# Two chained cross-attentions on one core: other PSUM banks for the scores of batches 0 and 1, two casts on another engine, other queue orders

## The chip, the cores and the metric

One NeuronCore of a Trainium2 chip runs the kernel. The metric is the device time of one execution in microseconds. Besides it stands the profile of one execution: its span runs from the first to the last instruction of the core. Engines: PE (matrix multiply), DVE (VectorE), ACT (ScalarE), POOL (GpSimd) and SP (which here only issues transfers).

## The reference

For 8 batches, with 256 query rows `x` (width 128) and 512 context rows `c` (width 64), two attentions run one behind the other:

```python
# layer 0: softmax over the queries (axis=1), then residual and layer norm
q, k, v = x@Wq + bq, c@Wk + bk, c@Wv + bv
w = softmax(q@k.T / sqrt(128), axis=queries)
h = x + w@v
y = (h - mean(h)) * rsqrt(var(h) + 1e-6) * gamma + beta
# layer 1: softmax over the context, output projection, residual
Q, K, V = y@Wq1 + bq1, c@Wk1 + bk1, c@Wv1 + bv1
out = y + (softmax(Q@K.T / sqrt(128), axis=context) @ V) @ Wo1 + bo1
```

## The kernel before

The weights are folded so that the scores come from the context itself: `W0` and `W1` are products of the query and key weights (with the bias rows), and a batch's scores are context rows times `g = W.T x`. For nearly exact fp32 products at the fp32r rate each operand is split in two. `cT_hl` holds the rounded context in its upper 64 partitions ("upper cast", `round_cT_hl`) and the remainder in its lower 64 (`low_cT`, a subtraction on POOL, L264); `cT_h1` holds the rounded context and the bias rows (`round_cT_h1`, a cast on DVE, L843). On the other side stand `g_hh` (rounded on ACT, L611, and copied into its upper half by `repeat_g0`, L663) and `g_lq` (the remainder, `low_g0` on DVE, L747). Batch 0 uses plain fp32 for its layer-0 scores (`g0_f`, L395).

One batch b passes these steps. Layer 0: `mm_g0` (PE, L382), rounding and remainder of g, `mm_s0` in two halves (PE, L411 and L412), `max0` per half (DVE, L759), `exp0` per half (ACT, L619 and L621), `invert_z0` (DVE, L766), `divide_ctx` (POOL, L273), `mm_rT` (PE, L511), `copy_rT` (DVE, L849), `mm_y` (PE, L523), `add_x`, `variance` (DVE), `invert_std` (four small POOL instructions), `norm` (half 0 on DVE, half 1 on ACT). Layer 1: `mm_ynT`, `copy_ynT` (ACT), `mm_g1`, `round_g1`, `low_g1` (DVE, L752), `repeat_g1` (DVE, L853), `mm_s1` (L445), `max1`, `exp1`, `mm_w1T`, `mm_r1T`, `mm_out`, `write_out`, and the store by SP. POOL also makes the residual terms (`residual1`).

All orders are written out by hand. Each engine runs one loop over an index i and in every turn calls the steps of several batches, which are then at different stages; `if_batch` drops what lies outside 0 to 7. An engine runs its instructions strictly in that order, and semaphores make it wait for others. So a step that waits holds up everything behind it on its engine.

PSUM has eight banks: `S0` takes two (four chunks of 128 context rows by 256 queries), `S1` two, `WT` two (bank4 and bank5, which also hold `RT` and `Y`), and bank6 and bank7 hold g, the transposed y and the output. In the kernel before all batches' layer-0 scores lie in `S0`, so `mm_s0` of a batch waits until `exp0` of the batch before has read that half (L388).

Once per kernel there are preparations for layer 1: `prepare_products` (PE, L362 and L363), `scale_weights` (DVE, L731 and L732), `prepare_values`, `prepare_bias`, `scale_bias`, `copy_weights` (ACT, L597 and L598), `shift_bc` (POOL, L334: beta plus the output bias, spread over the partitions) and `add_bias_rows` (DVE, L741 and L742, which needs `shift_bc`). Below, "batch b" is counted from 0, and a name such as max0(4,1) means step `max0` of batch 4, half 1.

The first loads are issued one by one on SP: for each group of batches the score operands (`xT`, `ctxT`) and the value operands (`ctx`, `x`), with the packed weights between them; transposed context of batch 0 goes out from ACT.

Of the kernel before, what the change touches and what calls it, by code (L numbers as in the profile page):

```python
# [59 lines left out]
LOADS = [(0, 1), (1, 2), (2, 3), (3, 4), (4, 6), (6, 8)]  # L60


def build(nc, xT, xr, ctxT, ctx, packA, packB, wv0, residual, out):
    es = ExitStack()
    with es:
# [90 lines left out]
        pwarm = S0[:, 2]  # L156

# [34 lines left out]
        g0_mm, g0_h, g0_l, g0_ready = sem("g0_mm"), sem("g0_h"), sem("g0_l"), sem("g0_ready")  # L192
        s0_mm, nmax0_ready, w0_ready = two("s0_mm"), two("nmax0_ready"), two("w0_ready")
# [23 lines left out]
        def _(sp):  # L217
# [38 lines left out]
        def _(pool):  # L256
# [69 lines left out]
            for i in range(-4, B + 5):  # L326
# [5 lines left out]
                if i == 1:  # L332
                    pool.wait_ge(res_in, 16)
                    pool.tensor_tensor(shift_bc[:, :], res_sb[:, 1], res_sb[:, 2], ALU.add).then_inc(shift_bc_ready, 1)  # L334
                if i == 2:
                    cast_cT_h1(5)
                if i == 3:
                    cast_cT_hl(5)

        @block.tensor  # L340
        def _(pe):
# [16 lines left out]
            def prepare_products():  # L358
                pe.wait_ge(pb_in, 16)
# [26 lines left out]
            def mm_s0(b, h):  # L386
                if b >= 1:
                    pe.wait_ge(w0_ready[h], b)  # L388
                if b < FP:
                    pe.wait_ge(g0_f_ready, b + 1)  # L390
                    pe.wait_ge(cT_in[load_of(b)], 16)
                    if b == 0:
                        pe.wait_ge(bias_rows, 1)
                    for c in range(2 * h, 2 * h + 2):
                        last = t.matmul(S0[:, c], ctxT_sb[:, b * M + c * P:b * M + (c + 1) * P], g0_f[:, :], start=True, stop=True)  # L395
                    last.then_inc(s0_mm[h], 1)
# [6 lines left out]
                pe.wait_ge(cT_ready, b + 1)  # L403
                if b < EARLY:
                    pe.wait_ge(cT_ra, b)
# [28 lines left out]
            def mm_s1(b, n):  # L434
                pe.wait_ge(g1_ready, b + 1)
                if b == 0:
                    pe.wait_ge(prep_act, 3)
                    pe.wait_ge(prep_dve, ADDED)
                if b < FP:
                    pe.wait_ge(cT_ready, b + 1)  # L440
# [106 lines left out]
            for i in range(-1, B + 5):  # L547
# [16 lines left out]
                if i == 2:  # L564
                    prepare_products()
# [10 lines left out]
                if_batch(mm_w1T, i - 5, 1)  # L576
                if i == 3:
# [9 lines left out]
        def _(act):  # L587
# [99 lines left out]
            for i in range(-3, B + 4):  # L687
                if_batch(norm, i - 2, 1)
                if i == 2:
                    copy_weights()  # L690
                if_batch(round_g0, i + 3)
                if i == -2:
                    round_cT_hl(1)
                    repeat_g0(1)
                if_batch(copy_r1T, i - 5)
# [255 lines left out]
```

## Time and profile before

| what | us |
|---|---|
| three runs | 77.3, 78.06, 81.17 |
| their median | 78.06 |
| the profiled execution, its own time | 78.09 |
| its span | 76.2 |
| outside the span | 1.89 |
| granted TensorE clock, mean | 1.000 |

The page lists busy time by engine, the chain that ended last and the costliest groups of instructions; the trace lists every instruction with its start, its length and what ended the idle time ahead of it. The timeline is read by engine: an instruction without a bracket at its end followed the one before it at once. Neighbours on one engine overlap a little at the ends, so the distance from start to start is what one costs its queue, and the length is what its reader waits for.

### The profile page before, as it was taken

To read this page: it belongs to the slowest core of one execution; us is meant where nothing else is said; L and a number is where in the kernel's file an instruction comes from. 1 tells how busy PE (TensorE), PEld (TensorE's weight loads), DVE (VectorE), ACT (ScalarE), POOL (GpSimd) and SP (SyncE) were. 2 spreads that over 40 slices of the span, in tenths; PEclk is the share of its full clock that TensorE was granted. 3 is DMA by queue.
4 is the path that set the end of the run, shared out by engine and by line. 5 is a ranking of instruction groups with operands and counts; after the bars stand their busy time and mean duration, and the time that the engine had idled before them with its cause. 6 is when DMAs were issued, how large, how long until landed. Compare 5 with 4: busy or idle time off the path is not lost.

```text
span 76.2 us, 1721 instructions
## 1 busy us (share of the span) xinstructions
PE 70.7 (93%) x434; PEld 51.7 (68%) x434; DVE 60.8 (80%) x180; ACT 55.7 (73%) x161; POOL 43.7 (57%) x84
## 2 busy tenths in 40 slices
PE   4999789999989969999999999999999989999970
PEld 3757474978758638688569947856976758486940
DVE  4456868599988899999968995976988988797640
ACT  3316899999999967999995987475278694939420
POOL 5938339386998949967964745652830890510200
DMA  0798889999934040000000020020002020100222
GB/s 11 241 256 243 223 245 311 181 266 182 322 101 131 0 138 4 0 0 0 0 0 9 0 69 0 0 69 4 0 14 63 0 73 0 46 23 0 77 69 69
DMA packets 5943, 6.55 MB, mean 86 GB/s; under 512 B 621, under 2 KB 4526, under 8 KB 5934
## 3 DMA queue, kind: packets, MB, share of 16 engines
q1 hardware_dynamic: 5550, 5.72, 28.5%
q0 software_dynamic: 160, 0.52, 2.3%
q10 hardware_dynamic: 224, 0.20, 0.8%
q8 instruction: 4, 0.07, 0.4%
q14 instruction: 5, 0.04, 0.2%
HBM read 5.39 MB, written 1.05 MB: 85 GB/s over the span
## 4 chain that ended last, share of the span: by engine, by line
PE 66%; ACT 16%; DVE 8%; issue 6%; DVEq 0%; ACTq 0%
PE WT L459 10%; PE WT L511 10%; PE bank L477 8%; PE S L445 5%; PE S L446 5%; PE S L347 4%; PE bank L432 4%; ACT w L621 4%; ACT w L619 4%; PE bank L535 4%; ACT g_hh L611 3%; PE bank L382 3%; PE WT L523 3%; ACT cT_hl L659 3%; DVE nmax L759 3%
## 5 line engine op out<-in xcount | busy, mean ns | idle before, releaser
L511 PE MATMUL WT<-w,ctxz 128*65 128x256 f32 x64 | 15.3, 381 | 0.0
L511 PEld LDWEIGHTS WT<-w,ctxz 128*65 128x65 f32 x64 | 8.4, 137 | 5.2 <-issue 1.2
L759 DVE TENSOR_REDUCE nmax<-S 128x2 f32<-128x512 f32 x16 | 10.9, 682 | 1.0 <-PE S L412 0.8
L273 POOL TENSOR_TENSOR ctxz<-ctx_sb,rz 128x130 f32<-128x130 f32 x16 | 7.2, 449 | 7.4 <-DVE rz L766 7.2
L639 ACT ACTIVATE w<-S,nmax 128x512 f32<-128x512 f32 x16 | 11.0, 687 | 0.2 <-DVE nmax L792 0.2
L792 DVE TENSOR_REDUCE nmax<-S 128x1 f32<-128x512 f32 x16 | 10.8, 677 | 0.2 <-PE S L446 0.2
L264 POOL TENSOR_TENSOR cT_hl<-ctxT_sb,cT_h 64x512 fp32r<-64x512 f32 x8 | 10.1, 1264 | 1.6 <-DVE cT_h L843 1.6
L646 ACT ACTIVATE w1T<-WT 128x512 f32<-128x512 f32 x8 | 4.8, 597 | 8.3 <-PE WT L459 8.3
L302 POOL TENSOR_TENSOR x1b<-x1g,bias_bc 128x256 f32<-128x256 f32 x8 | 5.8, 726 | 7.8 <-DVE o_sb L815 7.5
L459 PE MATMUL WT<-ident,w 128*128 128x128 f32 x64 | 9.7, 276 | 0.0
L411 PE MATMUL S<-g_hh,cT_hl 128*128 128x256 f32 x28 | 8.7, 332 | 1.0 <-ACT w L621 0.7
L459 PEld LDWEIGHTS WT<-ident,w 128*128 128x128 f32 x64 | 7.5, 140 | 3.1 <-issue 1.8
L619 ACT ACTIVATE w<-S,nmax 128x256 f32<-128x256 f32 x16 | 7.5, 471 | 0.5 <-DVE nmax L759 0.2
L445 PE MATMUL S<-cT_hl,g_hh 128*128 128x512 f32 x16 | 7.8, 489 | 0.0
L621 ACT ACTIVATE w<-S,nmax 128x256 f32<-128x256 f32 x16 | 7.5, 470 | 0.0
L412 PE MATMUL S<-g_lq,cT_h 97*128 97x256 f32 x28 | 7.3, 282 | 0.0
L411 PEld LDWEIGHTS S<-g_hh,cT_hl 128*128 128x128 f32 x28 | 5.3, 190 | 2.3 <-ACT w L621 1.9
L477 PE MATMUL bank<-w1T,ctx_sb 128*64 128x256 f32 x48 | 6.5, 391 | 0.3 <-issue 0.3
L446 PE MATMUL S<-cT_h,g_lq 97*128 97x512 f32 x16 | 6.4, 398 | 0.0
L283 POOL TENSOR_SCALAR var_eps<-mv 128x2 f32<-128x2 f32 x8 | 1.6, 197 | 7.9 <-DVE mv L777 7.8
L805 DVE COPY w1T<-WT 128x512 f32<-128x512 f32 x8 | 5.4, 677 | 0.8 <-PE WT L459 0.8
L298 POOL TENSOR_TENSOR x1g<-yn,res_sb 128x256 f32<-128x256 f32 x8 | 5.9, 735 | 0.0
(99 smaller groups left out, 165.0 us busy)
## 6 DMA issues: line engine op xcount, KB each, us to landing
out<-o_sb SPq DMA_DIRECT2D x7, 128.0 KB, 1.8
ctx_sb<-in_ctx SPq DMA_DIRECT2D x4, 130.0 KB, 4.0
ctx_sb<-in_ctx SPq DMA_DIRECT2D x2, 260.0 KB, 8.8
xT_sb<-in_xT SPq DMA_DIRECT2D x4, 128.0 KB, 3.6
x_sb<-in_xr SPq DMA_DIRECT2D x4, 128.0 KB, 4.0
xT_sb<-in_xT SPq DMA_DIRECT2D x2, 256.0 KB, 6.8
ctxT_sb<-in_ctxT SPq DMA_DIRECT2D x2, 256.0 KB, 7.8
x_sb<-in_xr SPq DMA_DIRECT2D x2, 256.0 KB, 8.9
```

The costliest lines, as they stand in the source:

```text
L264: pool.tensor_tensor(cT_hl[0:L, b], ctxT_sb[0:L, b * M:(b + 1) * M], cT_h1[0:L, b].bitcast(F32), ALU.subtract).then_inc(cT_ready, 1)
L411: t.matmul(S0[:, c], cT_hl[:, b, c * P:(c + 1) * P], g0_hh[:, b % 2], start=True, stop=False)
L445: t.matmul(S1[:, n], g1_hh[:, b % 2, n * P:(n + 1) * P], cT_hl[:, b], start=True, stop=False)
L446: t.matmul(S1[:, n], g1_lq[:, b % 2, n * P:(n + 1) * P], cT_h1[:, b], start=False, stop=True).then_inc(s1_mm[n], 1)
L459: last = t.transpose(WT[:, n, c], w1[:, b % 2, n, c * P:(c + 1) * P], ident[:, :])
L477: last = t.matmul((R1T_5 if b == 5 else R1T)[half], ctx_sb[:, b, c, 0:L], w1T[:, b % 2, c], start=(c < 2), stop=(c >= 2))
L511: last = t.matmul(RT, ctxz[:, b % 2, c], w0[:, b % 2, c], start=(c == 0), stop=(c == NM - 1))
L619: a.activation(w0[:, b % 2, 2 * h], S0[:, 2 * h], ACT.Exp, bias=nmax0[:, b % 2, 2 * h:2 * h + 1], accum_out=z0[:, b % 2, 2 * h:2 * h + 1])
L621: a.activation(w0[:, b % 2, 2 * h + 1], S0[:, 2 * h + 1], ACT.Exp, bias=nmax0[:, b % 2, 2 * h + 1:2 * h + 2], accum_out=z0[:, b % 2, 2 * h ...
L639: a.activation(w1[:, b % 2, n], S1[:, n], ACT.Exp, bias=nmax1[:, b % 2, n:n + 1], accum_out=z1[:, b % 2, n:n + 1]).then_inc(w1_ready[n], 1)
L759: v.tensor_reduce(nmax0[:, b % 2, 2 * h:2 * h + 2], S0[:, 2 * h:2 * h + 2], AX.X, ALU.max, negate=True).then_inc(nmax0_ready[h], 1)
L792: v.tensor_reduce(nmax1[:, b % 2, n:n + 1], S1[:, n], AX.X, ALU.max, negate=True).then_inc(nmax1_ready[n], 1)
```

## The change

- The scores of batch 0 go to four banks (both `S0` banks, bank4 and bank5), one chunk in each, and those of batch 1 to the two `S1` banks. Each chunk of batch 0 has its own semaphore, maximum (`max0_0`, 128x256) and exponential (`exp0_0`). `mm_s0` of batch 1 no longer waits for the exponentials of batch 0; `mm_s0` of batch 2 waits for those of batch 0.
- The upper casts of batches 2 and 3 move from ACT to DVE. The one of batch 1 stands ahead of the rounding of g of batch 1 on ACT.
- The loads are split (batches 4 and 5 apart) and issued in another order.
- `low_cT(1)` comes ahead of `low_cT(0)` on POOL; `shift_bc` on POOL moves from turn 1 to turn 3, behind `low_cT(5)`.
- `prepare_products` moves to the end of turn 2 on PE, with a wait for the exponentials of batch 1, whose scores lie where it writes; `scale_weights` moves from turn 3 to turn 4 on DVE, `add_bias_rows` within turn 5 from behind `low_g1` to ahead of `low_g0`, `copy_weights` from turn 2 to turn 3 on ACT. `norm` of half 0 on DVE stands ahead of `variance` and `copy_rT` from batch 1 on.

The core of the diff:

```diff
-LOADS = [(0, 1), (1, 2), (2, 3), (3, 4), (4, 6), (6, 8)]
+LOADS = [(0, 1), (1, 2), (2, 3), (3, 4), (4, 5), (5, 6), (6, 8)]
...
+        S0_0 = [S0A[:, 0:T], bank4[:, 0:T], S0B[:, 0:T], bank5[:, 0:T]]
+        S0_1 = [S1[:, c // 2, (c % 2) * T:(c % 2 + 1) * T] for c in range(NM)]
...
             load_scores(1)
-            load_values(0)
             load_scores(2)
+            load_context(0)
             sp.dma_start(wv0_sb[:, :], wv0).then_inc(small_in, 16)
-            load_values(1)
+            load_scores(3)
+            load_context(1)
+            load_x(0)
             sp.dma_start(pb[:, :], packB).then_inc(pb_in, 16)
-            load_scores(3)
+            load_scores(4)
...
-            for i in range(-4, B + 5):
+            low_cT(1)
+            low_cT(0)
+            for i in range(0, B + 5):
                 if_batch(divide_ctx, i, 0)
                 if_batch(invert_std, i - 2)
                 if_batch(divide_ctx, i, 1)
                 if_batch(residual1, i - 4)
                 if_batch(low_cT, i + 2)
-                if i == 1:
+                if i == 3:
                     pool.wait_ge(res_in, 16)
                     pool.tensor_tensor(shift_bc[:, :], res_sb[:, 1], res_sb[:, 2], ALU.add).then_inc(shift_bc_ready, 1)
...
             def prepare_products():
+                pe.wait_ge(w0_ready[1], 2)
...
             def mm_s0(b, h):
-                if b >= 1:
+                if b == 2:
+                    pe.wait_ge(w0_ready[0], 1)
+                    pe.wait_ge(w0_ready[1], 1)
+                if b >= 3:
                     pe.wait_ge(w0_ready[h], b)
...
-                if i == 2:
-                    prepare_products()
...
                 if_batch(mm_w1T, i - 5, 1)
+                if i == 2:
+                    prepare_products()
...
-                if 2 <= i + 4 < EARLY:
-                    round_cT_hl(i + 4)
+                if i == 0:
+                    round_cT_hl(4)
...
             for i in range(-1, B + 6):
                 if_batch(repeat_g1, i - 6)
+                if i > 5:
+                    if_batch(norm, i - 5, 0)
                 if_batch(variance, i - 4)
...
+                if i in (2, 3):
+                    round_cT_hl(i)
...
+                if i == 5:
+                    add_bias_rows()
                 if i > 1:
                     if_batch(low_g0, i)
                 if i == 4:
                     round_cT_h1(5)
-                if i == 3:
+                if i == 4:
                     scale_weights()
...
                 if_batch(low_g1, i - 5)
-                if i == 5:
-                    add_bias_rows()
```

How the instructions stand on the engines (the rows of the kernel after carry its own line numbers). First ACT behind its rounding of g of batch 0, before: `cT_hl<-ctxT_sb` is the upper cast, `g_hh<-bank` the rounding of g, `g_hh<-g_hh` the repeat, `w<-S` an exponential.

```order
L611 ACTIVATE g_hh<-bank,bg_high,high_g 97x256 [waits g0_mm]
L659 ACTIVATE cT_hl<-ctxT_sb 64x512 [waits cT_in1]
L663 ACTIVATE g_hh<-g_hh 64x256 [waits g0_l]
L619 ACTIVATE w,z<-S,nmax 128x256 [waits nmax0_ready_0]
L621 ACTIVATE w,z<-S,nmax 128x256
L619 ACTIVATE w,z<-S,nmax 128x256 [waits nmax0_ready_1]
L621 ACTIVATE w,z<-S,nmax 128x256
L659 ACTIVATE cT_hl<-ctxT_sb 64x512 [waits cT_in2]
L611 ACTIVATE g_hh<-bank,bg_high,high_g 97x256 [waits s0_mm_1,s0_mm_0,g0_mm]
L619 ACTIVATE w,z<-S,nmax 128x256 [waits nmax0_ready_0]
```

The same place after:

```order
L696 ACTIVATE cT_hl<-ctxT_sb 64x512 [waits cT_in1]
L640 ACTIVATE g_hh<-bank,bg_high,high_g 97x256 [waits g0_mm]
L657 ACTIVATE w,z<-S,nmax 128x256 [waits nmax0_first_0]
L700 ACTIVATE g_hh<-g_hh 64x256 [waits g0_l]
L657 ACTIVATE w,z<-WT,nmax 128x256 [waits nmax0_ready_0]
L657 ACTIVATE w,z<-S,nmax 128x256 [waits nmax0_first_1]
L657 ACTIVATE w,z<-WT,nmax 128x256 [waits nmax0_ready_1]
L640 ACTIVATE g_hh<-bank,bg_high,high_g 97x256 [waits s0_mm_1,s0_mm_0,g0_mm]
L648 ACTIVATE w,z<-S,nmax 128x256 [waits nmax0_ready_0]
```

The cast of batch 1 stands ahead of the rounding now, the repeat lies between the first two exponentials of batch 0, and the cast of batch 2 is gone from ACT.

DVE in its turn 5, from the maxima of batch 4 half 0 to the copy of g_hh of layer 1, before; `bias_bc<-S,shift_bc` is `add_bias_rows`, `g_lq<-bank` waiting for `g0_h` is `low_g0(5)`, and the one waiting for `g1_h` is `low_g1(0)`:

```order
L759 TENSOR_REDUCE nmax<-S 128x2 [waits w0_ready_0,s0_mm_0]
L766 RECIPROCAL rz<-z 128x2 [waits ctxz_ready_1,w0_ready_1]
L747 SCALAR_TENSOR_TENSOR g_lq<-bank,bg,g_hh 97x256 [waits g0_h]
L759 TENSOR_REDUCE nmax<-S 128x2 [waits w0_ready_1,s0_mm_1]
L786 TENSOR_TENSOR y<-WT,x_sb 128x256 [waits yn_ready_0,yn_ready_1,xr_in2,y_mm]
L766 RECIPROCAL rz<-z 128x2 [waits ctxz_ready_0,w0_ready_0]
L752 SCALAR_TENSOR_TENSOR g_lq<-bank,bg,g_hh 97x256 [waits g1_h]
L741 TENSOR_TENSOR bias_bc<-S,shift_bc 64x128 [waits shift_bc_ready]
L742 TENSOR_TENSOR bias_bc<-S,shift_bc 64x128
L853 CAST g_hh<-g_hh 64x256 [waits g1_l]
```

And after:

```order
L806 TENSOR_REDUCE nmax<-S 128x2 [waits w0_ready_0,s0_mm_0]
L820 RECIPROCAL rz<-z 128x2 [waits ctxz_ready_1,w0_ready_1]
L787 TENSOR_TENSOR bias_bc<-S,shift_bc 64x128 [waits shift_bc_ready]
L788 TENSOR_TENSOR bias_bc<-S,shift_bc 64x128
L793 SCALAR_TENSOR_TENSOR g_lq<-bank,bg,g_hh 97x256 [waits g0_h]
L806 TENSOR_REDUCE nmax<-S 128x2 [waits w0_ready_1,s0_mm_1]
L840 TENSOR_TENSOR y<-WT,x_sb 128x256 [waits yn_ready_0,yn_ready_1,xr_in2,y_mm]
L820 RECIPROCAL rz<-z 128x2 [waits ctxz_ready_0,w0_ready_0]
L798 SCALAR_TENSOR_TENSOR g_lq<-bank,bg,g_hh 97x256 [waits g1_h]
L907 CAST g_hh<-g_hh 64x256 [waits g1_l]
```

The two additions of `add_bias_rows`, with their wait for `shift_bc`, stand two rows behind the start of this piece and ahead of `low_g0(5)` instead of behind `low_g1(0)`.

POOL before, from `low_cT(3)` to the second half of `divide_ctx(2)`; `shift_bc<-res_sb` is the addition that DVE waits for there:

```order
L264 TENSOR_TENSOR cT_hl<-ctxT_sb,cT_h 64x512 [waits cT_in3,cT_r1]
L334 TENSOR_TENSOR shift_bc<-res_sb 128x128 [waits res_in]
L273 TENSOR_TENSOR ctxz<-ctx_sb,rz 128x130 [waits c_in2,rT_mm_0,rz0_ready_0]
```

After, from the second half of `divide_ctx(3)` (`ctxz<-ctx_sb` waiting for `rz0_ready_1`) on:

```order
L292 TENSOR_TENSOR ctxz<-ctx_sb,rz 128x130 [waits c_in3,rT_mm_1,rz0_ready_1]
L283 TENSOR_TENSOR cT_hl<-ctxT_sb,cT_h 64x512 [waits cT_in5,cT_r1]
L355 TENSOR_TENSOR shift_bc<-res_sb 128x128 [waits res_in]
L334 DMA cT_hl<-in_ctxT 64x1024
```

`shift_bc` now stands behind the division that waits for `invert_z0(3,1)` of DVE, and behind `low_cT(5)`.

## Rows read from the trace of the kernel before

**Rows 1.** The page, part 1: busy time, share of the span, instructions.
```profile
PE 70.7 (93%) x434; PEld 51.7 (68%) x434; DVE 60.8 (80%) x180; ACT 55.7 (73%) x161; POOL 43.7 (57%) x84
```

**Rows 2.** Chain that ended last: start us, us, what; where PE takes over, and its end.
```profile
28.58 0.44 PE bank L425 x2
...
73.80 0.35 DVE o_sb L825
```

**Rows 3.** PE timeline: start us, busy us, engine, line, shapes, [idle before <-releaser].
```profile
6.56 2.11 PE L395 MATMUL S<-g_f,ctxT_sb 65*128 65x256 f32 x8
...
13.19 0.35 PE L411 MATMUL S<-g_hh,cT_hl 128*128 128x256 f32 x1 [0.16 <-ACT g_hh L663]
...
17.75 0.60 PE L382 MATMUL bank<-xT_sb,W 128*97 128x256 f32 x2
...
32.91 0.36 PE L411 MATMUL S<-g_hh,cT_hl 128*128 128x256 f32 x1
```

**Rows 4.** ACT timeline, same columns.
```profile
9.93 0.48 ACT L621 ACTIVATE w<-S,nmax 128x256 f32<-128x256 f32 x1
...
10.52 0.63 ACT L659 ACTIVATE cT_hl<-ctxT_sb 64x512 fp32r<-64x512 f32 x1
...
11.64 0.46 ACT L619 ACTIVATE w<-S,nmax 128x256 f32<-128x256 f32 x1
...
12.68 0.41 ACT L663 ACTIVATE g_hh<-g_hh 64x256 fp32r<-64x256 f32 x1
...
18.52 0.56 ACT L611 ACTIVATE g_hh<-bank,bg_high,high_g 97x256 fp32r<-97x256 f32 x1
...
29.34 0.47 ACT L619 ACTIVATE w<-S,nmax 128x256 f32<-128x256 f32 x1
...
32.28 0.41 ACT L663 ACTIVATE g_hh<-g_hh 64x256 fp32r<-64x256 f32 x1
```

**Rows 5.** DVE timeline, same columns.
```profile
5.93 1.07 DVE L843 CAST cT_h<-ctxT_sb 64x512 fp32r<-64x512 f32 x1 [0.61 <-DMA ctxT_sb<-in_ctxT]
...
8.71 0.69 DVE L759 TENSOR_REDUCE nmax<-S 128x2 f32<-128x512 f32 x1 [0.17 <-PE S L395]
...
9.71 0.40 DVE L843 CAST cT_h<-ctxT_sb 64x512 fp32r<-64x512 f32 x1
...
13.17 0.41 DVE L849 COPY rT<-WT 65x256 f32<-65x256 f32 x1
...
15.82 0.15 DVE L731 TENSOR_TENSOR bq1b<-S,pb 128x1 f32<-128x1 f32 x1
...
16.11 0.68 DVE L759 TENSOR_REDUCE nmax<-S 128x2 f32<-128x512 f32 x1
...
19.12 0.48 DVE L747 SCALAR_TENSOR_TENSOR g_lq<-bank,bg,g_hh 97x256 fp32r<-97x256 f32 x1
...
23.37 0.15 DVE L766 RECIPROCAL rz<-z 128x2 f32<-128x2 f32 x1
...
23.86 0.48 DVE L747 SCALAR_TENSOR_TENSOR g_lq<-bank,bg,g_hh 97x256 fp32r<-97x256 f32 x1 [0.35 <-ACT g_hh L611]
...
26.02 0.29 DVE L741 TENSOR_TENSOR bias_bc<-S,shift_bc 64x128 f32<-64x128 f32 x1
...
26.67 0.41 DVE L853 CAST g_hh<-g_hh 64x256 fp32r<-64x256 f32 x1
...
28.44 0.68 DVE L759 TENSOR_REDUCE nmax<-S 128x2 f32<-128x512 f32 x1
```

**Rows 6.** POOL timeline, same columns.
```profile
5.47 1.26 POOL L264 TENSOR_TENSOR cT_hl<-ctxT_sb,cT_h 64x512 fp32r<-64x512 f32 x1 [1.21 <-DVE cT_h L843]
...
16.39 0.44 POOL L334 TENSOR_TENSOR shift_bc<-res_sb 128x128 f32<-128x128 f32 x1
...
24.29 0.40 POOL L273 TENSOR_TENSOR ctxz<-ctx_sb,rz 128x130 f32<-128x130 f32 x1
...
25.86 0.62 POOL L315 DMA_DIRECT2D cT_hl<-in_ctxT  x1
```

More of the change, by code:

```diff
@@ L386, in mm_s0 @@
             def mm_s0(b, h):
-                if b >= 1:
+                if b == 2:
+                    pe.wait_ge(w0_ready[0], 1)
+                    pe.wait_ge(w0_ready[1], 1)
+                if b >= 3:
                     pe.wait_ge(w0_ready[h], b)
-                if b < FP:
+                if b == 0:
                     pe.wait_ge(g0_f_ready, b + 1)
                     pe.wait_ge(cT_in[load_of(b)], 16)
[L392 to L396, printed above, removed]
+                    pe.wait_ge(bias_rows, 1)
+                    for c, done in ((2 * h, s0_first[h]), (2 * h + 1, s0_mm[h])):
+                        t.matmul(s0_chunk(0, c), ctxT_sb[:, c * P:(c + 1) * P], g0_f[:, :], start=True, stop=True).then_inc(done, 1)
                     return
@@ L402, in mm_s0 @@
                     pe.wait_ge(bias_rows_late, 2)
-                pe.wait_ge(cT_ready, b + 1)
+                pe.wait_ge(cT_ready, 1 if b == 1 else b + 1)
+                if b in (2, 3):
+                    pe.wait_ge(cT_r, b)
+                elif b < EARLY:
+                    pe.wait_ge(cT_ra, b if b == 1 else b - 2)
                 if b < EARLY:
-                    pe.wait_ge(cT_ra, b)
                     pe.wait_ge(cT_r1, b + 1)
@@ L436, in mm_s1 @@
                 if b == 0:
+                    pe.wait_ge(prep_dve, PREPARED)
+                if b == 0 and n == 0:
                     pe.wait_ge(prep_act, 3)
@@ L758, in max0, with max0_0 @@
                     dve.wait_ge(w0_ready[h], b - 1)
-                v.tensor_reduce(nmax0[:, b % 2, 2 * h:2 * h + 2], S0[:, 2 * h:2 * h + 2], AX.X, ALU.max,
+                scores = S1[:, h].rearrange("p (c t) -> p c t", c=2) if b == 1 else S0[:, 2 * h:2 * h + 2]
+                v.tensor_reduce(nmax0[:, b % 2, 2 * h:2 * h + 2], scores, AX.X, ALU.max,
                                 negate=True).then_inc(nmax0_ready[h], 1)
+            def max0_0(h, second):
+                c = 2 * h + second
+                dve.wait_ge((s0_first[h], s0_mm[h])[second], 1)
+                v.tensor_reduce(nmax0[:, 0, c:c + 1], s0_chunk(0, c), AX.X, ALU.max,
+                                negate=True).then_inc((nmax0_first[h], nmax0_ready[h])[second], 1)
             def invert_z0(b, h):
@@ L869, in _ @@
                 if_batch(copy_rT, i - 3)
-                if_batch(norm, i - 5, 0)
+                if i == 5:
+                    norm(0, 0)
                 if_batch(invert_z1, i - 7)
-                if_batch(max0, i - 1, 0)
+                if i in (2, 3):
+                    round_cT_hl(i)
+                if i == 2:
+                    invert_z0(0, 1)
+                if i > 1:
+                    if_batch(max0, i - 1, 0)
                 if_batch(copy_w1T, i - 7)
-                if_batch(invert_z0, i - 2, 1)
+                if i > 2:
+                    if_batch(invert_z0, i - 2, 1)
                 if_batch(max1, i - 6, 1)
@@ L886, in _ @@
                     write_out(5)
-                if_batch(max0, i - 1, 1)
+                if i > 1:
+                    if_batch(max0, i - 1, 1)
                 if i == -1:
```

66 lines of the change are left out of this document (49 added, 17 removed).

## The prediction

> **What bounds the kernel now.** I read the page's first part, then the chain of waits, then the timelines of the four compute engines from the start to about 36 us. PE is busy 93% of the span, DVE 80%, ACT 73%, POOL 57% [rows 1]. But that is a mean over two stages. The chain stands on PE from the transposes at 28.58 without leaving it until DVE's last output at 73.80 [rows 2]: in that stage only PE's own work counts, and the change leaves that work as it is. Ahead of 28.58 the batches are still filling the pipeline, ACT, DVE and PE take turns on the chain, and PE waits now and then. So the whole change is worth what it does to the moment from which PE runs unbroken, and the reader should follow one number through the start: by how much each engine is earlier or later than before at the same instruction.
>
> The last place where PE depends closely on others is the first half of the scores of batch 6. PE starts them at 32.91 [rows 3]; the copy of g_hh that they need runs on ACT from 32.28 for 0.41 [rows 4], so it is there at 32.69. The slack is 0.22 us. If ACT is later by more than that, PE and the end are later by the rest.
>
> **The front of the pipeline (gain).** Chunk 3 of batch 0's scores reaches DVE at 8.71 [rows 5]; the eight fp32 passes take 2.11 from 6.56 [rows 3], a quarter of that is 0.53 a chunk. Counting back three chunks, chunk 0 is there at 7.1 to 7.3; I take 7.3. The maximum over 128x256 is not in the trace: 0.69 for 128x512 [rows 5] bounds it above, 0.41 for a copy of 65x256 out of PSUM below [rows 5]; I take 0.41, the nearest in width. The first exponential starts at 7.74 and holds ACT for 0.59 where something else follows (9.93 to 10.52 [rows 4]); then the repeat 0.41, which with a hand-over of 0.03 puts exponential 1 at 8.77, exponentials 2 and 3 each 0.45 on (a pair and what follows takes 1.04, from 11.64 to 12.68 [rows 4], less 0.59), and ACT is free at 10.26. The exponentials of batch 0 end 0.26 earlier than before (10.52 [rows 4]) and the cast of 0.63 that stood there is gone.
>
> Then the maxima of batch 1 half 0 start at about 10.36 behind the reciprocal, end at 11.05, the exponentials start at 11.08, the repeat for batch 2 at 12.12, and PE starts the scores of batch 2 at 12.56 against 13.19 [rows 3], 0.63 earlier. From there to g of batch 4 PE runs the same instructions in another order, dense: 13.19 to 17.75 is 4.56 [rows 3]. So g of batch 4 starts at 17.12 and is done 0.60 later. Before, its rounding on ACT began at 18.52 [rows 4], held by a cast; now it begins at 17.75, and `low_g0(4)` on DVE, 19.12 before [rows 5], comes at 18.35: gain 0.77.
>
> The other edits of the front cost or give nothing by themselves. Batch 1's scores no longer wait for batch 0's exponentials, but then they wait for the same ACT to make the next ones, as counted above. The two casts on DVE (0.40 each by the one at 9.71 [rows 5]) lie where DVE waited for ACT. The loads in another order matter only where an instruction waits for one, which in these rows is the cast at 5.93, waiting for `ctxT` of batch 1 [rows 5]; that load keeps its place in the queue, behind three others. If a later load were late, the cover would be gone by its own delay.
>
> **DVE's turns 4 and 5 (the loss).** `scale_weights` now stands between `low_g0(4)` and `max0(3,1)`: 0.29, from 15.82 to 16.11 [rows 5]. So the reciprocal `invert_z0(3,1)`, 23.37 before, comes 0.48 earlier, at 22.89. Right behind it DVE now wants `shift_bc` from POOL for `add_bias_rows`. POOL makes it behind `divide_ctx(3,1)`, which needs that very reciprocal, and behind `low_cT(5)`. The wait cannot be shorter than that chain: the reciprocal itself 0.15 [rows 5], a hand-over of 0.05, division and subtraction 1.57 (24.29 to 25.86 [rows 6]), the addition 0.44 [rows 6], a hand-over of 0.03. DVE goes on at 25.13, having stood idle for about 2.2 us. Before, `shift_bc` was made at 16.39 [rows 6], long ahead, and DVE did not wait for it.
>
> Queued behind the wait on DVE are `low_g0(5)`, `max0(4,1)`, `add_x(2)`, the next reciprocal, `low_g1(0)` and its repeat, and PE and ACT wait for them. The two additions take 0.65 (26.02 to 26.67 [rows 5]), so `low_g0(5)` starts at 25.78 against 23.86 [rows 5]: 1.92 later. From there to the repeat of layer 1 before were 2.81 (23.86 to 26.67), in which the two additions stood; they are done already, so 2.16 is left; how much of that was waiting for ACT, which a late DVE no longer does, the rows do not split; I take 2.0 and keep 0.16 either way for the range. The repeat starts at 27.78 against 26.67, 1.11 later. From there to `max0(5,0)` the same five steps as before take 1.77 (26.67 to 28.44 [rows 5]), `norm` merely ahead of `variance`. `max0(5,0)` comes at 29.55 and ends at 30.23, so the exponentials of batch 5 start on ACT at 30.26 against 29.34 [rows 4], 0.92 later: before, they had 0.2 in hand over DVE. From there to the repeat for batch 6 ACT was dense before, 2.94 (29.34 to 32.28 [rows 4]). The repeat starts at 33.20, ends at 33.61, and PE starts the scores of batch 6 at 33.64 against 32.91: **0.73 later**. From there PE's unbroken work carries this to the end.
>
> **The sum.** The profiled execution took 78.09, 1.89 more than its span, and the median of the three runs is 78.06, so no correction is due: 78.09 + 0.73 = 78.8 us. The unknowns: the 128x256 maximum at half of 0.69 gives 0.07 back, at 0.69 it takes 0.28 more; chunk 0 at 7.1 gives 0.2; the dense stretches may be off by 0.3 in either direction. That leaves 78.2 to 79.5 for this case by itself.
>
> **Rivals.** (a) The front gain survives. PE's work ahead of 32.91 is done earlier by some 0.8, and if the 2.94 of ACT contains slack, or ACT takes batch 5 up sooner, PE waits for less. For it: PE is the engine of the chain from 28.58. Against it: the slack of 0.22 at the scores of batch 6. Without the wait for `shift_bc` at all, the gain of 0.48 at the reciprocal would grow to at most about 1.2, as DVE's 0.35 of waiting at 23.86 [rows 5] is ACT's to shorten; so this case ends between 76.9 and 78.1, around 77.4. Chance 0.25.
>
> (b) The casts on DVE run into POOL, and the front loses. The cast at 5.93 took 1.07 while POOL's subtraction ran from 5.47 for 1.26 [rows 5, 6], where the one at 9.71 took 0.40: 0.67 more. DVE has four casts now between the scores of batch 0 and the turn of batch 4, and POOL's divisions and subtractions run beside them. If two on the path are hit, 1.3 is added to the forecast: 80.1. The point from which it decides is the waiting that DVE has in hand ahead of `low_g0` in each turn, some 0.35 [rows 5]. Against it: the divisions wait for reciprocals queued on DVE itself, so most overlaps are short, and the cast for batch 1 now comes ahead of the subtraction that lengthened it. Chance 0.12.
>
> The Trainium skill, SBUF — State Buffer, section "Who interferes with whom", states that a cast of VectorE in its two-port mode and a GpSimd instruction take one shared pair of ports, the later of them blocked until the first is done. By that rule a cast that starts just behind a subtraction would lose nearly the whole 1.26, and case (b) would reach 80.1 with a single such meeting on the path. The trace agrees roughly with it: the cast at 5.93 ended at 7.00, soon after the subtraction ended at 6.73 [rows 5, 6].
>
> (c) The change does not do what it says: another bank, or more semaphores, brings a wait of its own, or the loads come too late for a batch. No row speaks for it; 0.08, spread evenly about 78.1.
>
> The forecast keeps 0.55.
>
> **How the numbers follow.** A measurement of this kernel tells about 2% from no change, that is 1.56 us: below 76.5 or above 79.62. The forecast's own span of 78.2 to 79.5 lies within, with a tail of one in ten above it: 0.055 slower. Case (a) ends below 76.5 in one of six, 0.04. Case (b) is slower in two of three, 0.08. Of (c) a little on both sides, 0.015 each. Together faster 0.05, slower 0.15, same 0.80. The range reaches into (a) as far as 77.2 and into (b) as far as 79.9.
>
> **What would show it.** In the new profile: DVE idle for about 2.2 us ahead of the first addition of `add_bias_rows`, ended by POOL's `shift_bc`; the scores of batch 2 starting near 12.6 and `low_g0(4)` near 18.4; `max0(5,0)` near 29.6; PE waiting for about 0.5 for the ACT repeat ahead of the scores of batch 6, at 33.6. The forecast is wrong if that idle is below 1.5 us, if ACT's exponentials of batch 5 start by 29.4 all the same, or if PE is unbroken from an earlier moment than before, with the end then below 78. Case (b) shows as DVE casts of about 1 us with POOL busy beside them.

## The result and the profile after

The changed kernel takes 80.49 us (median of four runs, 80.0 to 80.8) against 77.76 for the kernel before on the same chip: a ratio of 1.0366, with a 95% interval of 1.0267 to 1.0464. It is slower, by more than the forecast of 78.8 and beyond its range, which ended at 79.9. The profiled execution took 80.28, its span 78.4, 2.2 longer than the span before. Some executions run in a slower state, with a lower granted clock (0.958 instead of 1.000 in two of the four of e4 below, its profiled one among them), and the ratios leave these out.

Page of the kernel after, part 1, busy time by engine (compare [rows 1]):

```profile
PE 70.6 (90%) x434; PEld 51.0 (65%) x434; DVE 62.3 (79%) x184; ACT 54.4 (69%) x159; POOL 43.1 (55%) x84
```

PE's busy share fell from 93% to 90%. PE, ACT and POOL have no more work than before; DVE is busy 1.5 us longer (60.8 before), and a single cast that took 1.04 longer is the largest part of it, as read below. The rest of what was added is waiting. The chain that ended last says where (compare [rows 2]; columns: start us, us on the chain, what; "issue" is time on the chain for which the profile shows no wait):

```profile
17.72 0.57 ACT g_hh L640
...
18.72 0.18 DVE cT_h L897
...
19.01 1.07 issue
...
21.90 0.23 DVE mv L831 x2
...
22.21 0.19 POOL var_eps L302
...
23.74 0.40 POOL ctxz L292
...
24.32 1.02 issue
25.34 0.45 POOL shift_bc L355
...
26.47 0.48 DVE g_lq L793
...
33.83 0.73 issue
...
34.55 0.35 DVE yn L888
...
35.43 0.41 DVE rT L903
...
35.97 0.63 PE WT L488 x4
...
76.00 0.35 DVE o_sb L879
```

Read it downwards: a cast on DVE with 1.07 of nothing behind its start, `variance` (mv), POOL's `invert_std`, division, subtraction and `shift_bc`, DVE's `low_g0(5)`, and then a stretch on DVE that ends with the repeat of g of layer 1 (a cast; the 0.73 of "issue" at 33.83 lies inside it), `norm` and `copy_rT`, which releases PE at 35.97. Before, the chain stood on PE from 28.58 [rows 2]. The last output comes at 76.00 instead of 73.80.

PE timeline of the kernel after (compare [rows 3]; start us, us, engine, line, shapes, idle before and its releaser):

```profile
12.53 0.36 PE L438 MATMUL S<-g_hh,cT_hl 128*128 128x256 f32 x1 [0.70 <-DVE cT_h L897]
...
17.09 0.59 PE L404 MATMUL bank<-xT_sb,W 128*97 128x256 f32 x2
...
34.57 0.36 PE L438 MATMUL S<-g_hh,cT_hl 128*128 128x256 f32 x1 [0.66 <-ACT g_hh L700]
...
35.97 0.63 PE L488 MATMUL WT<-ident,w 128*128 128x128 f32 x4 [0.25 <-DVE rT L903]
```

The row at 35.97 is `mm_w1T(0,0)`, the transposes of half 0 of batch 0's weights in layer 1; they write where `copy_rT(4)` reads, so they wait for it. Below, "the transposes" are these.

PE is 0.66 ahead at the scores of batch 2 and at g of batch 4, and 1.66 behind at the scores of batch 6. DVE timeline of the same kernel (compare [rows 5]), same columns:

```profile
18.32 0.48 DVE L793 SCALAR_TENSOR_TENSOR g_lq<-bank,bg,g_hh 97x256 fp32r<-97x256 f32 x1 [0.27 <-ACT g_hh L640]
18.72 1.44 DVE L897 CAST cT_h<-ctxT_sb 64x512 fp32r<-64x512 f32 x1
...
23.39 0.15 DVE L820 RECIPROCAL rz<-z 128x2 f32<-128x2 f32 x1
...
25.82 0.29 DVE L787 TENSOR_TENSOR bias_bc<-S,shift_bc 64x128 f32<-64x128 f32 x1 [2.28 <-POOL shift_bc L355]
...
26.47 0.48 DVE L793 SCALAR_TENSOR_TENSOR g_lq<-bank,bg,g_hh 97x256 fp32r<-97x256 f32 x1
...
28.37 0.29 DVE L907 CAST g_hh<-g_hh 64x256 fp32r<-64x256 f32 x1
...
29.88 0.68 DVE L806 TENSOR_REDUCE nmax<-S 128x2 f32<-128x512 f32 x1
...
33.63 0.89 DVE L907 CAST g_hh<-g_hh 64x256 fp32r<-64x256 f32 x1
34.55 0.35 DVE L888 TENSOR_SCALAR yn<-y,mv,rstd 128x128 f32<-128x128 f32 x1
...
35.43 0.40 DVE L903 COPY rT<-WT 65x256 f32<-65x256 f32 x1
```

The wait for `shift_bc` is there: 2.28. So is something not counted: the cast of batch 5 took 1.44, where its like takes 0.40 [rows 5]. ACT (compare [rows 4]) and POOL (compare [rows 6]) of the same kernel:

```profile
26.98 0.41 ACT L700 ACTIVATE g_hh<-g_hh 64x256 fp32r<-64x256 f32 x1 [1.62 <-DVE g_lq L793]
...
30.59 0.47 ACT L648 ACTIVATE w<-S,nmax 128x256 f32<-128x256 f32 x1 [0.29 <-DVE nmax L806]
...
33.43 0.41 ACT L700 ACTIVATE g_hh<-g_hh 64x256 fp32r<-64x256 f32 x1
```

```profile
16.81 0.19 POOL L302 TENSOR_SCALAR var_eps<-mv 128x2 f32<-128x2 f32 x1 [0.43 <-DVE mv L831]
...
18.61 1.27 POOL L283 TENSOR_TENSOR cT_hl<-ctxT_sb,cT_h 64x512 fp32r<-64x512 f32 x1
...
23.59 0.19 POOL L308 TENSOR_TENSOR shift<-nmean,rstd 128x2 f32<-128x2 f32 x1
23.74 0.40 POOL L292 TENSOR_TENSOR ctxz<-ctx_sb,rz 128x130 f32<-128x130 f32 x1
...
32.41 0.72 POOL L321 TENSOR_TENSOR x1b<-x1g,bias_bc 128x256 f32<-128x256 f32 x1
33.10 1.27 POOL L283 TENSOR_TENSOR cT_hl<-ctxT_sb,cT_h 64x512 fp32r<-64x512 f32 x1
```

POOL's subtraction `low_cT(4)` began at 18.61, 0.11 ahead of the cast, and ran to 19.88; the cast ended at 20.16. Rows of the kernel before, from the timelines of DVE (the cast of batch 5, and the repeat of layer 1 for batch 1), POOL (`invert_std` of batch 0, the subtractions for batches 4 and 6) and PE (the transposes), show the opposite order for the cast of batch 5:

```profile
19.52 0.44 DVE L843 CAST cT_h<-ctxT_sb 64x512 fp32r<-64x512 f32 x1
...
32.19 0.58 DVE L853 CAST g_hh<-g_hh 64x256 fp32r<-64x256 f32 x1
```

```profile
18.21 0.19 POOL L283 TENSOR_SCALAR var_eps<-mv 128x2 f32<-128x2 f32 x1 [0.44 <-DVE mv L777]
...
20.18 1.26 POOL L264 TENSOR_TENSOR cT_hl<-ctxT_sb,cT_h 64x512 fp32r<-64x512 f32 x1
...
31.35 1.27 POOL L264 TENSOR_TENSOR cT_hl<-ctxT_sb,cT_h 64x512 fp32r<-64x512 f32 x1
```

```profile
33.97 0.30 PE L459 MATMUL WT<-ident,w 128*128 128x128 f32 x1
```

There the cast came 0.66 ahead of the subtraction. With the change DVE's cast came 0.80 earlier, but POOL's turn 1.4 to 1.57 earlier (`invert_std` 18.21 to 16.81, `low_cT(4)` 20.18 to 18.61), so POOL got there first.

A second meeting stands further on. The repeat of layer 1 for batch 1 began at 33.63, inside `low_cT(6)` (33.10 to 34.37), and took 0.89, where the one at 28.37 took 0.29. Before it met that subtraction nearer to its end (32.19, with 32.62 as the end) and took 0.58. So 0.31 more was lost there, on the chain, ahead of `norm` and `copy_rT(4)`.

At 34.57 the row names ACT's repeat as the releaser, but that repeat ended at 33.84, 0.73 ahead. POOL's `low_cT(6)` ended at 34.37, 0.20 ahead; the scores of batch 6 need it too. It stood behind `residual1` (32.41 and the row before), which stood behind a division and `invert_std` of batch 2, waiting for DVE. The experiments test these readings, save for the second meeting, which none of them takes away by itself.

### The profile page after: what moved, and what is told of

Same layout as the page of the kernel before. It is cut to its first block, busy times and chain, and to the rows that moved or that the text cites. A ratio compares the mean times of both kernels' runs of the same rounds, so it can differ in the third digit from the quotient of the medians.

```text
span 78.4 us, 1727 instructions
## 1 busy us (share of the span) xinstructions
PE 70.6 (90%) x434; PEld 51.0 (65%) x434; DVE 62.3 (79%) x184; ACT 54.4 (69%) x159; POOL 43.1 (55%) x84
## 3 DMA queue, kind: packets, MB, share of 16 engines
HBM read 5.39 MB, written 1.05 MB: 82 GB/s over the span
## 4 chain that ended last, share of the span: by engine, by line
PE 57%; DVE 20%; issue 10%; ACT 6%; POOL 3%; DVEq 0%; POOLq 0%; ACTq 0%
PE WT L540 9%; PE WT L488 7%; PE bank L506 5%; PE S L474 4%; PE S L368 4%; DVE nmax L806 4%; PE S L475 4%; PE bank L404 3%; PE bank L459 3%; PE bank L564 3%; PE WT L552 3%; DVE g_lq L798 2%; PE S L438 2%; DVE stats L828 2%; PE S L439 2%
## 5 line engine op out<-in xcount | busy, mean ns | idle before, releaser
L806 DVE TENSOR_REDUCE nmax<-S 128x2 f32<-128x512 f32 x14 | 9.5, 681 | 0.8 <-PE S L439 0.7
L648 ACT ACTIVATE w<-S,nmax 128x256 f32<-128x256 f32 x14 | 6.6, 472 | 2.5 <-DVE nmax L806 2.4
L650 ACT ACTIVATE w<-S,nmax 128x256 f32<-128x256 f32 x14 | 6.6, 469 | 0.0
```

The source lines that it names most:

```text
L806: v.tensor_reduce(nmax0[:, b % 2, 2 * h:2 * h + 2], scores, AX.X, ALU.max, negate=True).then_inc(nmax0_ready[h], 1)
```

## The experiments

Theory: three things make the kernel slow, the wait for `shift_bc`, the cast that meets POOL's subtraction, and two orders (`residual1` ahead of `low_cT` on POOL, `norm` ahead of `copy_rT` on DVE) that a late DVE turns into waits of PE. Rivals: the front itself (other banks, more semaphores, casts on DVE), or the loads.

**e1, `shift_bc` made early.** On POOL, in the changed kernel:

```diff
-                if i == 3:
+                if i == 1:
                     pool.wait_ge(res_in, 16)
```

> The kernel after, with POOL's shift_bc back in turn 1. Theory A (the wait of DVE for shift_bc, 2.28 us in the kernel after, is most of the loss): the wait is gone, low_g0(5) starts near 24.2 instead of 26.47, and the time falls by 1.5 to 2.2 us, to a ratio of 0.99 to 1.015 against the kernel before. Theory B (the cast of 1.44 us beside POOL's subtraction is most of it, and the wait only fills time that DVE would idle anyway): the wait goes, but ACT or PE is waited for in its place; the time falls by less than 0.7 us, ratio above 1.025.

78.44 us (ten runs, three at 77.4 and seven from 78.4 to 79.0), ratio 1.0036 (0.9981 to 1.0091). DVE no longer waits there, and the scores of batch 6 start at 32.70. By the medians the wait is worth 2.05 us of the 2.7 lost, by the ratios about 2.6. The cast of batch 5 still took 1.50.

**e2, the cast of batch 5 later.** On DVE, in the changed kernel:

```diff
-                if i == 4:
-                    round_cT_h1(5)
                 if i == 4:
                     scale_weights()
...
                     if_batch(max0, i - 1, 1)
+                if i == 4:
+                    round_cT_h1(5)
```

> The kernel after, with the cast of batch 5 into cT_h1 behind max0(3,1) on DVE, when POOL's subtraction for batch 4 should be over. Theory A: the cast takes 0.40 to 0.45 instead of 1.44, but the wait for shift_bc stays at about 2.2 us, the reciprocal ahead of it comes about 1.0 earlier, and the time falls by 0.5 to 1.0 us; ratio 1.02 to 1.03. Theory B: the time falls by 1.0 to 1.8 us, ratio 1.01 to 1.02.

79.43 us (79.32 to 79.6), ratio 1.0237 (1.0196 to 1.0278). Its DVE timeline:

```profile
19.80 0.54 DVE L897 CAST cT_h<-ctxT_sb 64x512 fp32r<-64x512 f32 x1
...
22.68 0.15 DVE L820 RECIPROCAL rz<-z 128x2 f32<-128x2 f32 x1
...
25.12 0.29 DVE L787 TENSOR_TENSOR bias_bc<-S,shift_bc 64x128 f32<-64x128 f32 x1 [2.28 <-POOL shift_bc L355]
```

The reciprocal comes 0.71 earlier, the end of the stall 0.70 earlier, the whole 1.06. The stall keeps its 2.28, so the time that the cast gives back is not lost in it. The cast now starts inside the subtraction (18.80 to 20.06) and ends at 20.34, 0.28 behind its end.

**e3, both.** The edits of e1 and e2 together.

> The kernel after, with both edits: shift_bc in turn 1 and the cast behind max0(3,1). If the two losses stand one behind the other on DVE (theory A with the cast as a second part), their gains add up: 2.5 to 3.3 us below the kernel after, ratio 0.97 to 0.99, faster than both kernels. If one hides the other (theory B), no lower than the better of the two single edits by more than 0.3 us.

77.41 us (77.17 to 77.92), ratio 0.9987 (0.9957 to 1.0017). 3.08 less than the changed kernel, where e1 and e2 alone give 2.05 and 1.06 by the medians. The profiles say the same without the start, which varies: from `low_g0(4)` to the scores of batch 6 the changed kernel takes 16.25 (18.32 to 34.57), e1 14.17 (from 18.53), e2 15.37 (from 18.51) and e3 13.32 (from 18.15). That is 2.08 and 0.88 less, and 2.93 with both: the two losses add. The kernel before takes 13.79 (19.12 to 32.91), so the two causes carry the whole loss against it. The clear gain over it that was expected did not come in the times: e3's profiled execution has the transposes 1.11 ahead of the kernel before (32.86 against 33.97), but the profiled execution of the kernel before was one of its longer ones, and how much of this is the start stays open. PE timeline of e3:

```profile
31.47 0.36 PE L438 MATMUL S<-g_hh,cT_hl 128*128 128x256 f32 x1 [0.41 <-issue]
...
32.86 0.63 PE L488 MATMUL WT<-ident,w 128*128 128x128 f32 x4 [0.24 <-DVE rT L903]
```

The two waits of PE that the kernel after has at 34.57 and 35.97 are still there, 0.41 and 0.24. e3 has the whole front of the change and is no slower than the kernel before, so the rival that the front itself loses falls.

**e4, the wait alone in the kernel before.** `shift_bc` to turn 3 on POOL and `add_bias_rows` ahead of `low_g0` on DVE:

```diff
-                if i == 1:
+                if i == 3:
                     pool.wait_ge(res_in, 16)
...
+                if i == 5:
+                    add_bias_rows()
                 if i > 1:
...
                 if_batch(low_g1, i - 5)
-                if i == 5:
-                    add_bias_rows()
```

> The kernel before, with shift_bc in turn 3 of POOL and add_bias_rows ahead of low_g0(5) on DVE, as in the kernel after; nothing else. Theory A: DVE waits 2.5 to 3 us for shift_bc (POOL reaches it later there), and the time rises by 1.5 to 2.5 us, ratio 1.02 to 1.035. Theory B: it rises by less than 0.7 us, ratio below 1.01.

79.75 and 79.94 us, ratio 1.0296 (1.0242 to 1.035): these two moves cost about 2.2 us without any other part of the change, about as much as undoing one of them gave in e1.

**e6, POOL's order alone.** `low_cT` ahead of `residual1` in the changed kernel:

```diff
-                if_batch(residual1, i - 4)
                 if_batch(low_cT, i + 2)
+                if_batch(residual1, i - 4)
```

> The kernel after, with low_cT ahead of residual1 on POOL in every turn; nothing else. Theory C: PE starts the scores of batch 6 near 33.9 (when ACT's repeat is done) instead of 34.57, and the time falls by 0.3 to 0.8 us, ratio 1.025 to 1.033. Theory D: the start and the time stay, ratio 1.035 or more.

80.31 us, ratio 1.0328 (1.027 to 1.0386): at the edge of the gain expected, and not told apart from the changed kernel. Its PE timeline:

```profile
34.33 0.36 PE L438 MATMUL S<-g_hh,cT_hl 128*128 128x256 f32 x1
...
36.03 0.63 PE L488 MATMUL WT<-ident,w 128*128 128x128 f32 x4 [0.56 <-DVE rT L903]
```

No wait is left at the scores of batch 6: POOL had been the releaser, as read above. This execution ran 0.37 late from its start on (`low_g0(4)` at 18.69, `low_g0(5)` at 26.84 against 26.47). Counted from there, the scores of batch 6 come 0.61 earlier but the transposes only 0.31, as PE then waits 0.56 for `copy_rT`. On DVE the repeat takes 0.29 now (at 33.99), but `norm` behind it 0.65 instead of 0.35 (at 34.31, beside `residual1` on POOL): half of what the repeat gained is lost again.

**e7, DVE's order alone.** `norm` of half 0 behind `copy_rT` again, save for batch 1:

```diff
-                if i > 5:
-                    if_batch(norm, i - 5, 0)
+                if i == 6:
+                    norm(1, 0)
...
-                if i == 5:
-                    norm(0, 0)
+                if i != 6:
+                    if_batch(norm, i - 5, 0)
```

> The kernel after, with norm of half 0 ahead of variance only for batch 1; behind copy_rT for later batches, as before. Theory C: copy_rT(4) comes 0.26 us earlier, w1T(0,0) follows near 35.7 instead of 35.97, and the time falls by 0.2 to 0.3 us, which is at the edge of what can be told. Theory D: no change.

79.86 us (79.67 to 80.79), ratio 1.0294 (1.0232 to 1.0356). PE's transposes start at 35.72 without a wait, the scores of batch 6 at 34.58 still with 0.66. Some 0.6 us by the medians, 0.25 by the transposes; its interval overlaps the changed kernel's.

**e5, all four.** e3 with the edits of e6 and e7.

> The kernel of e3_both, with low_cT ahead of residual1 on POOL in every turn, and norm of half 0 ahead of variance only for batch 1 (behind copy_rT for later batches, as before). Theory C (PE's last waits ahead of its unbroken stretch, at the scores of batch 6 and at the transposes for w1T(0,0), are ended by POOL's low_cT(6), which stands behind residual1, and by DVE's copy_rT(4), which stands behind norm(2,0)): PE starts the scores of batch 6 near 30.8 instead of 31.47, w1T(0,0) near 32.0 instead of 32.86, and the time falls by 0.5 to 0.9 us below e3_both, ratio 0.985 to 0.992. Theory D (ACT's repeat of g_hh is what PE waits for there, as the profile's row says): no change beyond 0.2 us.

76.56 us (76.19 to 77.36), ratio 0.984 (0.9792 to 0.9887): faster than both kernels, and below e3 by 0.85 in the medians and 0.46 in the profiled executions. Its PE timeline, and the repeat on its DVE timeline:

```profile
30.92 0.35 PE L438 MATMUL S<-g_hh,cT_hl 128*128 128x256 f32 x1
...
32.64 0.63 PE L488 MATMUL WT<-ident,w 128*128 128x128 f32 x4 [0.57 <-DVE rT L903]
```

```profile
30.59 0.85 DVE L907 CAST g_hh<-g_hh 64x256 fp32r<-64x256 f32 x1
```

The scores of batch 6 start as expected, near 30.8, but the transposes at 32.64 and not near 32.0. With `norm` out of the way, PE still waits 0.57 for `copy_rT`. The repeat ahead of it took 0.85 beside `residual1` (30.57 to 31.30), 0.56 more than its 0.29, which is the size of that wait. That the wait would go with this meeting was not tested.

**e8, the upper casts back on ACT.** e3 with batches 2 and 3's upper casts on ACT:

```diff
-                if b in (2, 3):
-                    pe.wait_ge(cT_r, b)
-                elif b < EARLY:
-                    pe.wait_ge(cT_ra, b if b == 1 else b - 2)
                 if b < EARLY:
+                    pe.wait_ge(cT_ra, b)
...
-                if i == 0:
-                    round_cT_hl(4)
+                if 2 <= i + 4 < EARLY - 1:
+                    round_cT_hl(i + 4)
...
-                if i in (2, 3):
-                    round_cT_hl(i)
```

> The kernel of e3_both, with the upper casts of batches 2 and 3 back on ACT (0.63 us each) and off DVE. If the front gain that was forecast (0.63 to 0.77 us at the scores of batch 2 and at low_g0(4)) comes from these casts and reaches the end, the time rises by 0.4 to 0.9 us above e3_both, ratio 1.004 to 1.012. If the front is hidden by what follows on DVE and POOL, it rises by less than 0.2 us.

78.05 us (77.56 to 79.43), ratio 1.0038 (1.0002 to 1.0073), 0.64 slower than e3 by the medians, 0.4 by the ratios, whose intervals just overlap. So this part of the change seems to earn time, but it is not shown: in the profiles e8 started 1.02 later than e3 (first maximum at 7.47 against 6.45), and from there to `low_g0(4)` both take about the same (11.60 and 11.70, where e5 takes 11.41).

**e9 and e12, the loads.** The order of the loads as in the kernel before, in e5 (e9) and in the changed kernel (e12); the first part of the edit, which is the same in both (`load_values` is the context and x of a group together):

```diff
             load_scores(1)
+            load_values(0)
             load_scores(2)
-            load_context(0)
             sp.dma_start(wv0_sb[:, :], wv0).then_inc(small_in, 16)
+            load_values(1)
+            sp.dma_start(pb[:, :], packB).then_inc(pb_in, 16)
             load_scores(3)
-            load_context(1)
-            load_x(0)
-            sp.dma_start(pb[:, :], packB).then_inc(pb_in, 16)
...
```

> The kernel of e5_combined, with the loads issued in the order of the kernel before (contexts and values together, residual ahead of batch 2), the groups of batches 4 and 5 still apart. If the order of the loads costs and gives nothing, as the prediction has it: within 0.3 us of e5_combined, ratio 0.980 to 0.990. If the new order brings part of the gain: 0.4 us or more above it, with an engine waiting for a transfer that is not waited for in e5_combined.

77.64 us, ratio 0.9963 (0.9927 to 1.0): about 1 us slower than e5, where nothing was expected.

> The changed kernel with one thing undone: the loads are issued in the order of the kernel before. Theory A (the order of the loads is worth about 0.9 us, as e9 against e5 suggests): about 0.9 us slower than the changed kernel, 81.0 to 81.6 us, ratio 1.044 to 1.052. Rival B (the order is worth nothing, and the 0.9 us of e9 were the start's variation from run to run): 80.0 to 80.8 us, ratio 1.030 to 1.041, as the changed kernel. In between, 1.041 to 1.044, leaves it open. In the profile, A has the first product of g and the first maximum later than the changed kernel's 4.37 and 6.91, with a wait for a load named.

80.12 us (79.87 to 80.34), ratio 1.0318 (1.0278 to 1.0358): within what B says (the order is worth nothing), and not what A says. In the profiles, the first maximum of batch 0 starts at 7.44 in e9 and 6.82 in e5, and e9's first product of g waits 0.90 for a load that stands ahead of everything reordered; of their difference in the profiled executions (77.41 against 76.74) that is nearly all. In e12 the first maximum starts at 6.53. So in the changed kernel the order is worth nothing; whether e5 profits from it, or e9 had late starts, stays open. e12's DVE timeline adds something else:

```profile
15.78 1.01 DVE L894 CAST cT_h<-ctxT_sb 64x512 fp32r<-64x512 f32 x1
...
18.79 0.41 DVE L894 CAST cT_h<-ctxT_sb 64x512 fp32r<-64x512 f32 x1
...
22.60 0.15 DVE L817 RECIPROCAL rz<-z 128x2 f32<-128x2 f32 x1
...
25.58 0.29 DVE L784 TENSOR_TENSOR bias_bc<-S,shift_bc 64x128 f32<-64x128 f32 x1 [2.84 <-POOL shift_bc L352]
```

The meeting has moved to another cast (1.01, that of batch 5 now 0.41), the reciprocal is 0.79 earlier than in the kernel after, but DVE goes on only 0.24 earlier: the stall grew to 2.84, for a reason given below.

**e11 and e10, the cast ahead of `low_g0(4)`.** In the changed kernel (e11) and in e5 (e10):

```diff
+                if i == 4:
+                    round_cT_h1(5)
                 if i > 1:
                     if_batch(low_g0, i)
-                if i == 4:
-                    round_cT_h1(5)
```

In e5 the cast is taken from its place behind `max0(3,1)` instead.

> The kernel after, with the same move alone: the cast of batch 5 ahead of low_g0(4). If the cast's 1.44 us was waiting for POOL's subtraction to end: it takes 0.40, invert_z0(3,1) comes 1.1 to 1.4 us earlier, the wait for shift_bc stays at 2.2 to 2.3, and the time falls by 0.9 to 1.4 us, ratio 1.018 to 1.026. If the cast is slow for another reason, such as the transfer of its operand, it stays above 1 us, and so does the time.

78.95 us (78.71 to 79.05), ratio 1.0173 (1.0124 to 1.0222), 1.54 less than the changed kernel, a little more than expected. The cast starts at 17.64, ahead of the subtraction at 18.42, and takes 0.40. This execution started early (`low_g0(3)` at 13.98 against 14.31); counted from there the transposes come 1.05 earlier. The wait for `shift_bc` is 2.52, where 2.2 to 2.3 was expected.

> The kernel of e5_combined, with the cast of batch 5 into cT_h1 ahead of low_g0(4) on DVE, where DVE waits 0.27 us for ACT and POOL's subtraction has not begun. If a cast is held only by a POOL instruction that began first: it takes 0.40 instead of 0.61 and is half hidden by the wait, and the time falls by 0.2 to 0.5 us, ratio 0.978 to 0.982. If DVE and POOL slow each other whatever the order, the subtraction or the division beside it grows by as much, and the time stays within 0.2 us.

76.59 us, ratio 0.9866 (0.9825 to 0.9906): the same as e5, where 0.2 to 0.5 less was expected. The cast takes 0.40 here too, against 0.61 in e5, but no gain shows. Why can't be read from one profile: e10's first maximum starts at 7.52, 0.70 later than e5's.

## Why the prediction was wrong

By its own steps, forecast and measured (starts in us; the row of the transposes is from its term of +0.73 on the 33.97 of the kernel before):

| step | forecast | measured |
|---|---|---|
| scores of batch 2 | 12.56 | 12.53 |
| g of batch 4 | 17.12 | 17.09 |
| `low_g0(4)` | 18.35 | 18.32 |
| `invert_z0(3,1)` | 22.89 | 23.39 |
| wait for `shift_bc` | 2.2 (2.09 by its own steps, 23.04 to 25.13) | 2.28 |
| `low_g0(5)` | 25.78 | 26.47 |
| repeat of layer 1 | 27.78 | 28.37 |
| `max0(5,0)` | 29.55 | 29.88 |
| exponentials of batch 5 | 30.26 | 30.59 |
| scores of batch 6 | 33.64 | 34.57 |
| transposes `mm_w1T(0,0)` | 34.70 | 35.97 |

**Right, in part by luck: the front.** Three places within 0.03, with the 128x256 maximum at 0.42 where 0.41 was taken. But two deviations cancel on the way there. The first maximum came at 6.91 and not at 7.3, and the repeat for batch 2 at 11.88 and not at 12.12. PE then started 0.24 behind the end of that repeat, where 0.03 had been taken (0.24 in e12 and e8 too; the cast that the row at 12.53 names can't be what PE waited for, as in e12 it ended at 12.87, behind PE's start at 12.58). Right are also the place and about the size of the stall, and that `shift_bc` ends it.

**Failed: "so the reciprocal comes 0.48 earlier, at 22.89".** It came level with before, 23.39. The step moved DVE by itself; it did not walk POOL. `low_g0(3)` came 1.11 earlier (15.42 before, 14.31 after) and the 0.29 of `scale_weights` behind it was gone, so `variance` and with it POOL's whole turn came 1.4 to 1.57 earlier; the cast of batch 5 follows `low_g0(4)`, which waits for ACT, and came only 0.80 earlier. So the cast fell behind the subtraction and lost 1.04. Some 0.5 of it reached the reciprocal; most of the rest was made up on the way, where before DVE had waited 0.21 ahead of `copy_rT` and `norm` had taken 0.17 longer. This is rival (b)'s mechanism, given 0.12, and its sign, a DVE cast of about 1 us with POOL busy beside it. It counted two meetings of casts; the trace has one that costs its full 1.04 and, later, the repeat's, which cost 0.31 more than before. Its argument against itself, that most overlaps are short, was what misled. e2 and e11 take the meeting away, or nearly so, in two ways and give 1.06 and 1.54 back. The Trainium skill, SBUF — State Buffer, section "Who interferes with whom", says that the later of a cast in a two-port mode and a GpSimd instruction is blocked until the first is done. The trace agrees but for 0.12: the cast, 0.40 by itself, ended 0.28 behind the subtraction here, 0.28 in e2, and 0.27 in the kernel before [rows 5, 6].

**Half right: what bounds the stall.** The step named the chain from the reciprocal over POOL. But `invert_std`, which waits for `variance`, stands ahead of the division in POOL's queue. In the kernel after it ended at 23.78, 0.24 behind the reciprocal (23.54), so it was `variance` that bounded the stall. In e12 POOL ran without a wait from 17.49, when `variance` of batch 0 released it, and `invert_std` of batch 1 ended at 23.56; the reciprocal came 0.79 earlier and gained 0.24. The rows of the kernel before say it too: the reciprocal ended at 23.52, the division began at 24.29 [rows 5, 6]. So an earlier reciprocal would not have ended the wait at the forecast's 25.13 in any case, unless POOL were earlier too.

**Failed: "the copy of g_hh that they need runs on ACT", the last close dependence.** ACT came at 33.43, forecast 33.20, and by itself would have let PE start at about 33.87. The remaining 0.70 is POOL's `low_cT(6)`. PE starts 0.20 to 0.21 behind its end in four kernels: 34.37 and 34.57 here, 32.49 and 32.70 in e1, 33.67 and 33.88 in e2, 31.26 and 31.47 in e3; and in e6, with `low_cT` moved ahead, the wait is gone. In the kernel before it ended at 32.62: by that gap it left PE a slack of 0.09 at 32.91, and not the 0.22 that ACT left.

**Failed: "`norm` merely ahead of `variance`" at no cost.** It also stands ahead of `copy_rT(4)`, for which PE waits 0.25 at 35.97. e7 takes that wait away; with POOL's order alone (e6) it grows to 0.56, so either repair alone leaves the other wait, and together with e3 they bring 0.85 by the medians. The longer repeat ahead of `norm`, 0.31 more than before, is part of the same delay.

**Right, with a doubt: the loads** cost nothing in the changed kernel (e12); e9 leaves it open for e5.

**The sum.** Against the forecast's +0.73 the span grew by 2.2. `low_g0(5)` was 0.69 later than forecast, but the terms behind it were too long by 0.10 up to the repeat of layer 1 and by 0.26 up to `max0(5,0)`, which hid about half of that. Up to the scores of batch 6, 0.93 more (0.23 over ACT, 0.70 POOL), up to the transposes 0.34 more (0.25 of it the wait for `copy_rT`), behind them 0.2. The probability of 0.8 for no change that could be measured rested on costs that were walked on three engines and not on the fourth.

## What to carry to other kernels

When a change brings one engine's work forward, walk all engines, and ask for each pair that shares something which of the two now comes first: the price of a meeting is set by the order, not by the amount of work. A step that is made early and needed late should stay early on an engine with a queue of its own; moving both ends towards each other costs the whole queue between them. And where two waits stand behind one another on the bound engine, repairing one shows little (some 0.3 each in the traces of e6 and e7): repair both before judging.

## What was not expected of the hardware

- A DVE cast of 64x512 that starts inside a POOL subtraction of 1.26 ends 0.27 to 0.29 us behind it: lengths of 1.44 in the kernel after and 0.54 in e2, against 0.40 alone. One that starts in the last 0.04 of it loses nothing (from 15.71 in the kernel after, 0.40, with the subtraction's end at 15.75). The shorter repeat of 64x256 ends 0.15 behind (34.52 against 34.37).
- What comes next on POOL may or may not go ahead of the cast. In e12 a division followed POOL's subtraction (14.89 to 16.15) at once, and the cast from 15.78 ended at 16.79, 0.29 behind the division's end at 16.50: it waited for both. In e11 a division followed a subtraction that ended at 8.85 at once too, but the cast from 8.67 ended at 9.13, 0.28 behind the subtraction, and it was the division that took longer, 0.56 instead of 0.40.
- The start varies from execution to execution: the first maximum of batch 0 begins between 6.25 (e11) and 7.52 (e10) in kernels whose start is the same code. Part of it is on PE: the first products of g take 0.67 in e11 (from 4.28) and 1.17 in e10 (from 4.44); why is not shown. Single profiles that differ by less than this at the front are no evidence for an edit. Distances between rows hold better: from the first maximum to `low_g0(4)` it is 11.41 in the kernel after, e5, e6 and e9.
- The releaser in a row can be wrong by an engine: the row at 34.57 names ACT, done 0.73 earlier. The test is the gap from an engine's end to the start, which for POOL was 0.20 to 0.21 four times.
